# A gate's biases kept once per partition instead of once per token tile, in a transformer block with routed experts

## The chip, the cores and the metric

The kernel runs on one core of a Trainium2 chip, in one launch. The metric is the device time of that core in microseconds (us); lower is better. A core has five engines with queues of their own: TensorE (PE) for matrix products, VectorE (DVE), ScalarE (ACT), GpSimd (POOL) and SyncE (SP), which here only issues transfers. Sixteen DMA engines do the transfers. Engines wait for each other and for transfers through semaphores.

## The reference

The input x has 8 batch rows of 512 tokens with 128 features, all float32. A modulation made of a small condition c gives six vectors for each batch row (sa, ca, ga, sb, cb, gb), and two sublayers follow:

```
h = layernorm(x) * (1 + ca) + sa
x = x + ga * attention(h)        # 16 heads of 64, causal, biases on Q, K, V and O
h = layernorm(x) * (1 + cb) + sb
x = x + gb * experts(h)

experts(cur):                    # R = 4 rounds, E = 4 experts of width F = 512, the two best are used
    for r in range(R):
        logits = cur @ Wg[r] + bg[r]          # bg is 4 x 4
        vals, idx = top_k(logits, 2)
        w = softmax(vals); cw = w spread over the 4 experts
        hmid = gelu(cur @ W1[e] + b1[e])
        cur = cur + sum over e of cw[e] * (hmid @ W2[e] + b2[e])
    return cur
```

The change touches `bg`, 16 numbers (64 bytes), one row of four for each round.

## The kernel before, in words

All of it is written out by hand: each engine has its own program, with its order fixed in the code, and waits on counts of semaphores. Products in which both factors matter are split in a high and a low part of float32r and summed over three matmuls (L465 to L467 for projections, L649 to L651 and L664 to L666 for the experts).

**Attention** goes over 8 batch rows with 8 pairs of heads each, one pair a step. The table `ORDER` (L62) lists for every engine what it does in a step. For TensorE that is: the scores of the next pair (L521, 8 matmuls, which the profile counts as 16), the turning of probabilities into key-major form by transposes (L562), projections (L465 to L467), and last the values weighted by the probabilities of the pair before (L546, 16). Sets of four transposes for the norms (L587) and the gated result (L579) come once a row.

The turned probabilities come by two ways. Blocks off the first key tile are turned by TensorE (L562) and copied by VectorE and ScalarE (L909, L774). Those of the first key tile take another way: VectorE turns 32x32 blocks into the tile `blocks` (L918, L919), SP stores `blocks` in device memory (512 KB, L412), waits until that has landed, and reads it back in another arrangement into `pt0` with four transfers of 128 KB (L417). `values` on TensorE (L531) waits for those. VectorE may not write `blocks` again before the store has landed (L914). In its order L918 stands ahead of the key projection's bias, the copies of turned tiles and the reciprocals.

SP's program in the attention part is only this: `blocks_step(b, s)` (L407), eight times for a row, one after another. In the first batch row `load_experts(s)` (L394) is called behind each of these steps: W1 behind step 0 and W2 behind step 1 (1 MB each), Wg behind step 2 (8 KB, 512 pieces of 16 bytes from different places of device memory), and the biases behind step 3. These load four times the same 64 bytes for all 128 partitions, once for each token tile, since `bg_sb` is [128, 4 rounds, 4 tiles, 4 experts]:

```
for t in range(TILES):
    sp.dma_start(bg_sb[:, :, t, :], bg_d.partition_broadcast(P)).then_inc(ld_ffn, 16)
```

The target of each is four pieces of 16 bytes, 64 bytes apart, in every partition. W1, W2, Wg and the four bias loads all count on the semaphore `ld_ffn` (7 x 16 = 112). It is waited for behind row 0 by ScalarE (L799, L868), and behind attention by TensorE (L705), VectorE (L1208) and GpSimd (L1373).

**The expert part** treats two batch rows at a time, 8 units (row and expert) in each of the 4 rounds and 4 pairs of rows. Per unit TensorE makes the hidden layer (L649 to L651) and the second product (L664 to L666), ScalarE the gelu (L819) and the high part (L824), VectorE the low part (L1101) and the share (L1109), GpSimd the sum (L1327). The gate runs beside it, 32 times: `gates` (L1048) in pieces between the low parts. Part 1 makes the logits of 4 tiles x 4 experts (L1060), part 2 adds the biases of the round (L1063) and starts the comparisons (L1067, L1068), which read the logits with repeated indices; later pieces rank them. Here TensorE waits for little.

Of the kernel before, what the change touches and what calls it, by code (L numbers as in the profile page):

```python
# [11 lines left out]
P = 128  # L12
# [10 lines left out]
def adaln_block(nc, ins, out):  # L23
    x_d, qw_d, qb_d, kw_d, kb_d, vw_d, vb_d, ow_d, ob_d, wg_d, bg_d, w1_d, b1_d, w2_d, b2_d, c_d, wmod_d = ins
    B, S, D = x_d.shape
    H, _, DH = qw_d.shape
    R, _, E = wg_d.shape
    F = w1_d.shape[2]
    TILES = S // P
# [55 lines left out]
    with ExitStack() as whole:  # L85
        def sb(ctx, name, shape, dt=F32):
            return ctx.enter_context(nc.sbuf_tensor(name, shape, dt))

        def sem(name):
            return whole.enter_context(nc.semaphore(name))  # L90
# [7 lines left out]
        modT = sb(whole, "modT", [P, 6, B])  # L98
        biasT = sb(whole, "biasT", [P, 48])
        wg_sb = sb(whole, "wg_sb", [P, R * E])  # L100
        bg_sb = sb(whole, "bg_sb", [P, R, TILES, E])

        wg_all = sb(whole, "wg_all", [P, R, P], F32R)
        wg_now = sb(whole, "wg_now", [P, P], F32R)
# [21 lines left out]
        ld_ffn = sem("ld_ffn")  # L126
# [204 lines left out]
        dve_gate = sem("dve_gate")  # L331
# [23 lines left out]
        def loops(eng, body):  # L355


            body(0, 0, 0, True, False)
            with eng.Fori(0, PAIRED - 1) as pb:
                with eng.Fori(1, R - 1) as r:  # L360
                    body(pb, r, pb * R + r, False, False)
                body(pb, R - 1, pb * R + R - 1, False, True)
                body(pb + 1, 0, pb * R + R, True, False)
            with eng.Fori(1, R - 1) as r:
                body(PAIRED - 1, r, r + (PAIRED - 1) * R, False, False)
            body(PAIRED - 1, R - 1, PAIRED * R - 1, False, True)
# [5 lines left out]
        def _(sp):  # L372
# [21 lines left out]
            def load_experts(s):  # L394

                if s == 0:
                    sp.dma_start(w1_raw[:, :].rearrange("p (e f) -> p e f", e=E), w1_d.rearrange("e h f -> h e f")).then_inc(ld_ffn, 16)
                if s == 1:
                    sp.dma_start(w2_raw[:, :].rearrange("p (e c h) -> p e c h", e=E, c=FC),
                                 w2_d.rearrange("e (c p) h -> p e c h", p=P)).then_inc(ld_ffn, 16)  # L400
                if s == 2:
                    sp.dma_start(wg_sb[:, :].rearrange("p (r e) -> p r e", r=R), wg_d.rearrange("r h e -> h r e")).then_inc(ld_ffn, 16)
                if s == 3:
                    for t in range(TILES):
                        sp.dma_start(bg_sb[:, :, t, :], bg_d.partition_broadcast(P)).then_inc(ld_ffn, 16)

            def blocks_step(b, s):  # L407

# [11 lines left out]
            for s in range(PAIRS):  # L420
                blocks_step(0, s)
                load_experts(s)
# [40 lines left out]
        def _(pe):  # L463
# [238 lines left out]
                    if opening and n == 4:  # L702
                        turn_normal("h2", B - 1, ps[7])

            pe.wait_ge(ld_ffn, 16 * (3 + TILES))  # L705
            loops(pe, body)

            n, e, q = LAST, LAST % E, PAIRED * R - 1
# [20 lines left out]
        def _(act):  # L729
# [46 lines left out]
            def step(b, s):  # L776
                for part, i in ORDER["act"]:
                    if part == "scores" and there(scored(b, s)[0]):
                        exps(*scored(b, s), i)
                    if part == "rows" and s == H_SLOT and there(b + 1):  # L780
                        normed(b + 1)
                    if part == "turn" and there(b):
                        turned(b, s)
                    if part == "values" and there(weighted(b, s)[0]):
                        attended(*weighted(b, s))
                    if part == "items":
                        for what in items(b, s, i):
                            item(*what)
# [7 lines left out]
                step(-1, s)  # L796
            for s in range(PAIRS):
                step(0, s)
            act.wait_ge(ld_ffn, 16 * (3 + TILES))  # L799
            act.wait_ge(pool_wg, 1)  # L800
            by_row = wg_sb[:, :].rearrange("p (r e) -> p r e", e=E)
            wide = wg_all[:, :, :].rearrange("p r (a x) -> p r a x", x=32)
# [62 lines left out]

            load(0, 0)
            nc.scalar.copy(cur_hi[0][:, :], cur_all[:, 0:S]).then_inc(act_chi, 1)
            act.wait_ge(ld_ffn, 16 * (3 + TILES))  # L868
            for e in ACT_SPLITS:
                nc.scalar.copy(w1_hi[:, e, :], w1_raw[:, e * F:(e + 1) * F]).then_inc(ffn_act_whi, 1)  # L870
            for e in ACT_SPLITS:
# [7 lines left out]
        def _(dve):  # L879
# [168 lines left out]
            def gates(k, r, q, part):  # L1048
                base = (q * ROWS + k) * GATE
                by_j = logit[:, :, :].unsqueeze(2).to_broadcast([P, TILES, E, E])  # L1050
                by_e = logit[:, :, :].unsqueeze(3).to_broadcast([P, TILES, E, E])
                if part == 0:
                    dve.wait_ge(pe_gate, q * ROWS + k + 1)
                    for g in range(TILES):
                        rows = slice(32 * g, 32 * g + 32)
                        last = nc.vector.transpose(turned_logit[rows, :, :].rearrange("p t x -> p (t x)"), ps[6][rows, P * g:P * g + P])
                    last.then_inc(dve_gate, 1)
                if part == 1:
                    dve.wait_ge(dve_gate, base + 1)
                    nc.vector.tensor_tensor(logit[:, :, :], turned_logit[:, :, 0:E], turned_logit[:, :, E:2 * E], ALU.add).then_inc(dve_gate, 1)  # L1060
                if part == 2:
                    dve.wait_ge(dve_gate, base + 2)
                    nc.vector.tensor_tensor(logit[:, :, :], logit[:, :, :],  # L1063
                                            bg_sb[:, bass.ds(r, 1), :, :].rearrange("p r t e -> p (r t) e"), ALU.add).then_inc(dve_gate, 1)
                    dve.wait_ge(dve_gate, base + 3)

                    nc.vector.tensor_tensor(gt[:, :, :, :], by_j, by_e, ALU.is_gt).then_inc(dve_gate, 1)  # L1067
                    nc.vector.tensor_tensor(eq[:, :, :, :], by_j, by_e, ALU.is_equal).then_inc(dve_gate, 1)  # L1068
                if part == 3:
                    dve.wait_ge(dve_gate, base + 5)  # L1070
                    nc.vector.tensor_tensor(eq[:, :, :, :], eq[:, :, :, :],
                                            earlier[:, :, :].unsqueeze(1).to_broadcast([P, TILES, E, E]), ALU.mult).then_inc(dve_gate, 1)
                    dve.wait_ge(dve_gate, base + 6)
                    nc.vector.tensor_tensor(gt[:, :, :, :], gt[:, :, :, :], eq[:, :, :, :], ALU.add).then_inc(dve_gate, 1)
                if part == 4:
                    dve.wait_ge(dve_gate, base + 7)
                    nc.vector.tensor_reduce(rank[:, :, :], gt[:, :, :, :], AX_X, ALU.add).then_inc(dve_gate, 1)
                    dve.wait_ge(dve_gate, base + 8)
                    nc.vector.tensor_scalar(chosen[:, :, :], rank[:, :, :], 2.0, 0.5, ALU.is_lt, ALU.mult).then_inc(dve_gate, 1)
                if part == 5:  # L1080
                    dve.wait_ge(dve_gate, base + 9)
                    nc.vector.tensor_tensor(picked[:, :, :], logit[:, :, :], chosen[:, :, :], ALU.mult).then_inc(dve_gate, 1)
                    dve.wait_ge(dve_gate, base + 10)
                    nc.vector.tensor_reduce(pair_sum[:, :], picked[:, :, :], AX_X, ALU.add).then_inc(dve_gate, 1)
                    dve.wait_ge(dve_gate, base + 11)

                    nc.vector.scalar_tensor_tensor(out=gap[:, :, :], in0=pair_sum[:, :].unsqueeze(2).to_broadcast([P, TILES, E]),
                                                   scalar=-1.0, in1=logit[:, :, :], op0=ALU.mult, op1=ALU.add).then_inc(dve_gate, 1)
# [52 lines left out]
            def body(pb, r, q, first, last):  # L1141
                opening = first and not there(pb - 1)
                final = last and isinstance(pb, int)
                for n in range(UNITS):
                    if opening and n == 0:
                        gates(0, r, q, 0)
                        split_second_weights()
                        gates(0, r, q, 1)
                        gates(0, r, q, 2)
# [55 lines left out]
                    nc.vector.tensor_tensor(w2_lo[:, e, :, :], w2_raw[:, w].rearrange("p (c d) -> p c d", d=D),  # L1205
                                            w2_hi[:, e, :, :].bitcast(F32), ALU.subtract).then_inc(ffn_dve_wlo, 1)

            dve.wait_ge(ld_ffn, 16 * (3 + TILES))  # L1208
            dve.wait_ge(f_const, 2)
            nc.vector.memset(cw2[:, :], 0.0).then_inc(dve_waited, 1)  # L1210
            loops(dve, body)
# [23 lines left out]
        def _(pool):  # L1235
# [80 lines left out]
            def split_cur(k, q, src):  # L1316

                pool.sem_inc(pool_waited, 1)
                nc.gpsimd.tensor_scalar(cur_hi[k][:, :], src, 1.0, 1.0, ALU.mult, ALU.mult).then_inc(pool_chi, 1)
                pool.wait_ge(pool_chi, q * ROWS + k)  # L1320
                nc.gpsimd.tensor_tensor(cur_lo[k][:, :], src, cur_hi[k][:, :].bitcast(F32), ALU.subtract).then_inc(pool_clo, 1)
# [48 lines left out]
            round_weights(0)  # L1370
            pool.wait_ge(dve_item["h2"], 2)
            split_cur(1, 0, cur_all[:, S:2 * S])
            pool.wait_ge(ld_ffn, 16 * (3 + TILES))  # L1373
            for i, e in enumerate(POOL_SPLITS):
                w = slice(e * F, (e + 1) * F)
                split_weights(w1_raw[:, w], w1_hi[:, e, :], w1_lo[:, e, :], 2 * i + 1)
# [25 lines left out]
```

## Time and profile before

| | us |
|---|---|
| median of three runs | 1371.06 (1370.81 to 1371.28) |
| the profiled execution | 1367.77 |
| its span, from the first to the last instruction | 1365.8 |
| TensorE busy | 1318.9 |
| VectorE busy | 1039.5 |
| ScalarE busy | 1029.5 |
| GpSimd busy | 652.5 |
| mean granted clock of TensorE | 0.991 |

The span is that of one execution under the profiler; the attention part takes some 630 us of it, the expert part the rest. In the profile PE is a matmul, PEld a load of weights, SPq the queue of SyncE. "<-" behind an idle time names what ended it. Matmuls overlap, so that durations in a merged piece exceed the distance of their starts; distances of starts are what counts.

### The profile page before, as it was taken

What the parts mean: (1) busy time and instruction counts of PE and PEld (TensorE: products, weight loads), DVE (VectorE), ACT (ScalarE), POOL (GpSimd) and SP (SyncE); (2) the same over time, 40 slices, a digit from 0 to 9 for tenths busy, and PEclk for the clock granted to TensorE, in tenths of its full rate; (3) what the DMA queues carried; (4) which work ended last, traced back from release to release, by engine and by line L of the source; (5) the groups of instructions that cost most, each with busy time, mean ns of one, the idle gap of its engine ahead of it and who ended that gap; (6) DMA issues with size and microseconds to landing.
All of it is one profiled execution on the core that took longest, in us unless ns stands there. A gap on an engine that the chain in (4) does not pass through costs nothing.

```text
span 1365.8 us, 26980 instructions
## 1 busy us (share of the span) xinstructions
PE 1318.9 (97%) x6874; PEld 982.5 (72%) x6874; DVE 1039.5 (76%) x2938; ACT 1029.5 (75%) x2374; POOL 652.5 (48%) x891
## 2 busy tenths in 40 slices
PE   6969999999999999996999999999999999999998
PEld 4646666666666666654788888788887888888887
DVE  6848879787878888876777777777777777777776
ACT  5747777767777777774787888788887888887886
POOL 5646766677677667665333323233333333333332
PEclk9989999999999999998999999999999999999999
DMA  6523333333333333331111121111111110211011
GB/s 152 170 86 112 114 124 108 110 122 112 119 108 118 113 108 123 117 116 49 60 32 62 34 68 45 59 38 54 54 55 42 53 60 33 70 39 63 31 62 47
DMA packets 84029, 110.80 MB, mean 81 GB/s; under 512 B 18853, under 2 KB 57306, under 8 KB 83930
## 3 DMA queue, kind: packets, MB, share of 16 engines
q1 hardware_dynamic: 83786, 109.41, 24.7%
q14 instruction: 77, 0.63, 0.1%
q8 instruction: 22, 0.36, 0.1%
q10 hardware_dynamic: 144, 0.39, 0.1%
HBM read 73.86 MB, written 35.91 MB: 80 GB/s over the span
## 4 chain that ended last, share of the span: by engine, by line
PE 84%; DVE 5%; issue 4%; POOL 2%; DMA 2%; ACT 1%; SPq 1%; DVEq 0%; POOLq 0%; ACTq 0%
PE bank L546 10%; PE bank L521 9%; PE bank L649 8%; PE bank L651 8%; PE bank L666 8%; PE bank L650 8%; PE bank L665 8%; PE bank L664 8%; PE bank L562 5%; PE bank L465 4%; PE bank L467 4%; PE bank L466 4%; POOL prob L1263 2%; DMA prob_blocks<-blocks 1%; DVE norm L945 1%
## 5 line engine op out<-in xcount | busy, mean ns | idle before, releaser
L1101 DVE TENSOR_TENSOR hid_lo<-bank,hid_hi 128x512 fp32r<-128x512 f32 x512 | 344.4, 688 | 162.4 <-ACT hid_hi L824 158.4
L819 ACT ACTIVATE bank<-bank,biasT 128x512 f32<-128x512 f32 x512 | 342.4, 670 | 112.6 <-PE bank L651 109.6
L1327 POOL TENSOR_TENSOR cur<-cur,share 128x512 f32<-128x512 f32 x127 | 164.3, 1294 | 488.0 <-DVE share L1109 477.5
L1263 POOL TENSOR_SCALAR prob<-prob,rinv 128x256 f32<-128x256 f32 (+3 forms) x512 | 262.4, 536 | 181.8 <-DVE rinv L927 181.8
L763 ACT ACTIVATE prob<-neg_s,negmax 128x256 f32<-128x256 f32 (+3 forms) x512 | 281.5, 552 | 48.2 <-DVE negmax L902 47.7
L902 DVE CUSTOM_DVE_ANT_0 neg_s<-bank,mask 128x256 f32<-128x256 f32 (+3 forms) x512 | 220.1, 487 | 100.3 <-PE bank L521 95.4
L824 ACT CAST hid_hi<-bank 128x512 fp32r<-128x512 f32 x512 | 295.5, 614 | 0.0
L649 PE MATMUL bank<-cur_hi,w_hi 128*128 128x512 f32 x512 | 202.7, 396 | 4.8 <-DVE hid_lo L1101 4.2
L651 PE MATMUL bank<-cur_hi,w_lo 128*128 128x512 f32 x512 | 201.2, 393 | 0.0
L650 PE MATMUL bank<-cur_lo,w_hi 128*128 128x512 f32 x512 | 201.0, 393 | 0.0
L666 PE MATMUL bank<-hid_hi,w_lo 128*128 128x512 f32 x508 | 197.8, 389 | 0.0
L664 PE MATMUL bank<-hid_hi,w_hi 128*128 128x512 f32 x508 | 197.7, 389 | 0.0
L665 PE MATMUL bank<-hid_lo,w_hi 128*128 128x512 f32 x508 | 197.6, 389 | 0.0
L546 PE MATMUL bank<-pt,v_sb 128*64 128x512 f32 (+3 forms) x1024 | 154.1, 443 | 13.9 <-DMA pt<-prob_blocks 13.5
L521 PE MATMUL bank<-k_sb,q_sb 64*128 64x256 f32 (+3 forms) x1024 | 156.2, 444 | 2.3 <-DVE pt L909 1.4
L546 PEld LDWEIGHTS bank<-pt,v_sb 128*64 128x64 f32 x1024 | 69.3, 138 | 105.2 <-issue 95.4
L769 ACT ACTIVATE att<-bank,biasT 128x512 f32<-128x512 f32 x64 | 44.0, 687 | 123.0 <-PE bank L546 123.0
L649 PEld LDWEIGHTS bank<-cur_hi,w_hi 128*128 128x128 f32 x512 | 96.8, 189 | 30.6 <-DVE hid_lo L1101 6.1
L562 PEld LDWEIGHTS bank<-ident,prob 128*128 128x128 f32 x768 | 83.1, 141 | 46.1 <-issue 28.1
L651 PEld LDWEIGHTS bank<-cur_hi,w_lo 128*128 128x128 f32 x512 | 97.0, 190 | 21.0
L650 PEld LDWEIGHTS bank<-cur_lo,w_hi 128*128 128x128 f32 x512 | 97.0, 190 | 20.0
L665 PEld LDWEIGHTS bank<-hid_lo,w_hi 128*128 128x128 f32 x508 | 95.4, 188 | 19.8
(151 smaller groups left out, 1980.2 us busy)
## 6 DMA issues: line engine op xcount, KB each, us to landing
prob_blocks<-blocks SPq DMA_DIRECT2D x64, 512.0 KB, 2.6
pt<-prob_blocks SPq DMA_DIRECT2D x256, 128.0 KB, 2.9
cwb<-expert_weights SPq DMA_DIRECT2D x128, 256.0 KB, 3.7
expert_weights<-cwT SPq DMA_DIRECT2D x128, 2.0 KB
out_x<-x_sb SPq DMA_DIRECT2D x7, 256.0 KB, 2.4
w_raw<-in_L_ffn_W SPq DMA_DIRECT2D x1, 1024.0 KB, 5.6
prob<-in_L_attn_Q_w SPq DMA_DIRECT2D x1, 512.0 KB, 5.6
prob<-in_L_attn_K_w SPq DMA_DIRECT2D x1, 512.0 KB, 7.3
```

The costliest lines, as they stand in the source:

```text
L546: last = nc.tensor.matmul(ps[4][h * DH:(h + 1) * DH, j * P:S], v_sb[head * 2 // H][:, j, v], weights_of(pair, h, j), start=(j == 0), stop= ...
L649: nc.tensor.matmul(ps[c][:, :], w1_hi[:, e, w], cur_hi[k][:, :], start=True, stop=False)
L650: nc.tensor.matmul(ps[c][:, :], w1_hi[:, e, w], cur_lo[k][:, :], start=False, stop=False)
L651: nc.tensor.matmul(ps[c][:, :], w1_lo[:, e, w], cur_hi[k][:, :], start=False, stop=True).then_inc(pe_hid, 1)
L664: last = nc.tensor.matmul(y[:, :], w2_hi[:, e, c, :], hid_hi[n % 2][:, c, :], start=(c == 0), stop=False)
L665: last = nc.tensor.matmul(y[:, :], w2_hi[:, e, c, :], hid_lo[n % 2][:, c, :], start=False, stop=False)
L666: last = nc.tensor.matmul(y[:, :], w2_lo[:, e, c, :], hid_hi[n % 2][:, c, :], start=False, stop=(c == FC - 1))
L763: nc.scalar.activation(prob[:, head % 4, w], neg_s[i][:, h, :], ACT.Exp, scale=-1.0, bias=negmax[:, h, i:i + 1], accum_out=sums[:, head % ...
L819: nc.scalar.activation(ps[c][:, :], ps[c][:, :], ACT.Gelu_apprx_tanh, bias=biasT[:, b1:b1 + 1]).then_inc(act_hid, 1)
L824: nc.scalar.copy(hid_hi[n % 2][:, c, :], ps[c][:, :]).then_inc(act_hi, 1)
L1101: nc.vector.tensor_tensor(hid_lo[n % 2][:, c, :], ps[c][:, :], hid_hi[n % 2][:, c, :].bitcast(F32), ALU.subtract).then_inc(dve_lo, 1)
L1263: last = nc.gpsimd.tensor_scalar(prob[:, head, w], prob[:, head, w], rinv[:, head, i:i + 1], 1.0, ALU.mult, ALU.mult)
```

## The change

`bg_sb` loses its axis of tiles. The biases come with one transfer instead of four, the destination of which is 64 contiguous bytes in each partition. The addition reads the four biases of the round for each of the four tiles, by repeating them (a step of 0). The semaphore count that the engines wait for falls from 112 to 64.

```
-        bg_sb = sb(whole, "bg_sb", [P, R, TILES, E])
+        bg_sb = sb(whole, "bg_sb", [P, R, E])
...
                 if s == 3:
-                    for t in range(TILES):
-                        sp.dma_start(bg_sb[:, :, t, :], bg_d.partition_broadcast(P)).then_inc(ld_ffn, 16)
+                    sp.dma_start(bg_sb[:, :, :], bg_d.partition_broadcast(P)).then_inc(ld_ffn, 16)
...
-            pe.wait_ge(ld_ffn, 16 * (3 + TILES))
+            pe.wait_ge(ld_ffn, 16 * 4)
...
                     nc.vector.tensor_tensor(logit[:, :, :], logit[:, :, :],
-                                            bg_sb[:, bass.ds(r, 1), :, :].rearrange("p r t e -> p (r t) e"), ALU.add).then_inc(dve_gate, 1)
+                                            bg_sb[:, bass.ds(r, 1), :].to_broadcast([P, TILES, E]), ALU.add).then_inc(dve_gate, 1)
```

The wait is changed in the same way at L799, L868, L1208 and L1373.

## Rows read from the trace of the kernel before

**Rows 1.** The page: busy us of each engine; TensorE's granted clock in 40 slices.

```profile
PE 1318.9 (97%) x6874; PEld 982.5 (72%) x6874; DVE 1039.5 (76%) x2938; ACT 1029.5 (75%) x2374; POOL 652.5 (48%) x891
...
PEclk9989999999999999998999999999999999999999
```

**Rows 2.** Waits: engine, line, releaser: us in total, times, longest.

```profile
PE bank L546 <- DMA pt<-prob_blocks: 13.5, 2, 12.3
PE bank L649 <- DVE hid_lo L1101: 4.2, 3, 3.6
...
DVE hid_lo L1101 <- ACT hid_hi L824: 158.4, 216, 2.8
...
DVE blocks L918 <- issue: 9.8, 1, 9.8
```

**Rows 3.** Timeline of TensorE, 49 to 95 us: start, duration, what.

```profile
49.71 2.43 PE L521 MATMUL bank<-k_sb,q_sb 64*128 64x256 f32 x16
...
56.72 2.37 PE L546 MATMUL bank<-pt,v_sb 128*64 128x512 f32 x16 [0.36 <-DVE pt L909]
...
61.39 1.53 PE L562 MATMUL bank<-ident,prob 128*128 128x128 f32 x12
...
73.73 0.60 PE L587 MATMUL bank<-ident,norm 128*128 128x128 f32 x4
86.64 4.53 PE L546 MATMUL bank<-pt,v_sb 128*64 128x512 f32 x16 [12.32 <-DMA pt<-prob_blocks]
...
94.18 1.53 PE L562 MATMUL bank<-ident,prob 128*128 128x128 f32 x12
```

**Rows 4.** Busy time by windows; the last three numbers: clock, DMA share, GB/s.

```profile
86.64:94.18 7.54, 7.54 (x33) 3.67 (x33) 1.38 (x7) 2.29 (x7) 2.87 (x5) 0.61 0.27 76
...
79.00:80.00 1.00, 0.00 (x0) 0.00 (x0) 0.00 (x0) 0.00 (x0) 0.00 (x0) 0.50 0.34 120
```

**Rows 5.** Timeline of TensorE: the scores of two steps, eight steps apart.

```profile
137.78 2.43 PE L521 MATMUL bank<-k_sb,q_sb 64*128 64x256 f32 x16
...
211.21 2.43 PE L521 MATMUL bank<-k_sb,q_sb 64*128 64x256 f32 x16
```

**Rows 6.** The chain that ended last, 74 to 100 us: start, us, what.

```profile
64.78 17.26 DMA prob_blocks<-blocks
...
83.44 3.07 DMA pt<-prob_blocks
```

**Rows 7.** Timeline of SP's queue: start, time of the issue, what.

```profile
55.45 0.34 SPq L412 DMA_DIRECT2D prob_blocks<-blocks  x1
58.14 1.74 SPq L417 DMA_DIRECT2D pt<-prob_blocks  x4
...
82.11 1.75 SPq L417 DMA_DIRECT2D pt<-prob_blocks  x4
```

**Rows 8.** Everything that touches `bg_sb`: ns min/median/max, first and last start.

```profile
L1063 DVE TENSOR_TENSOR logit<-logit,bg_sb x32: 161/165/174, 636.2 to 1334.1; 128x16 f32<-128x16 f32 x32
L405 SPq DMA_DIRECT2D bg_sb<-in_L_ffn_bg x4: 434/507/508, 59.9 to 61.5; - x4
...
DMA to landing us min/median/max: 7.9/14.4/19.3
```

**Rows 9.** The DMA packets that moved from 64.8 to 77 us.

```profile
DMA packets 1337, 0.02 MB, mean 2 GB/s; under 512 B 1337, under 2 KB 1337, under 8 KB 1337
```

**Rows 10.** The DMA packets that moved from 55.0 to 55.5 us.

```profile
DMA packets 389, 0.04 MB, mean 83 GB/s; under 512 B 354, under 2 KB 389, under 8 KB 389
```

**Rows 11.** Busy time by windows, 638 to 646 us, columns as in rows 4.

```profile
638.00:646.00 8.00, 6.86 (x16) 4.80 (x17) 6.43 (x16) 3.46 (x8) 3.22 (x4) 0.57 0.00 1
```

**Rows 12.** Three VectorE lines: ns min/median/max, first and last start.

```profile
L1067 DVE TENSOR_TENSOR gt<-logit x32: 224/224/1178, 636.4 to 1334.3; 128x64 f32<-128x64 f32 x32
...
L1074 DVE TENSOR_TENSOR gt<-gt,eq x32: 224/226/541, 639.6 to 1338.7; 128x64 f32<-128x64 f32 x32
...
L1101 DVE TENSOR_TENSOR hid_lo<-bank,hid_hi x512: 676/691/694, 638.2 to 1357.4; 128x512 fp32r<-128x512 f32 x171
```

More of the change, by code:

```diff
@@ L798, in _ @@
                 step(0, s)
-            act.wait_ge(ld_ffn, 16 * (3 + TILES))
+            act.wait_ge(ld_ffn, 16 * 4)
             act.wait_ge(pool_wg, 1)
@@ L867, in _ @@
             nc.scalar.copy(cur_hi[0][:, :], cur_all[:, 0:S]).then_inc(act_chi, 1)
-            act.wait_ge(ld_ffn, 16 * (3 + TILES))
+            act.wait_ge(ld_ffn, 16 * 4)
             for e in ACT_SPLITS:
@@ L1206, in split_second_weights @@
                                             w2_hi[:, e, :, :].bitcast(F32), ALU.subtract).then_inc(ffn_dve_wlo, 1)
-            dve.wait_ge(ld_ffn, 16 * (3 + TILES))
+            dve.wait_ge(ld_ffn, 16 * 4)
             dve.wait_ge(f_const, 2)
@@ L1372, in _ @@
             split_cur(1, 0, cur_all[:, S:2 * S])
-            pool.wait_ge(ld_ffn, 16 * (3 + TILES))
+            pool.wait_ge(ld_ffn, 16 * 4)
             for i, e in enumerate(POOL_SPLITS):
```

## The prediction

> **What bounds the kernel now.** I began with the page. TensorE is busy for 1318.9 of the 1365.8 us of the span, so time can come only from stretches in which it stands still or runs at its lower clock; the clock row is at 9 or 10 tenths in all 40 slices but for dips to 8, one of them in the third slice, 68 to 102 us [rows 1]. The list of waits then names TensorE's one large wait: 12.3 us, once, in front of the matmuls that weight the values (L546), until a transfer into `pt0` has landed [rows 2]. The timeline places it. In an ordinary step the value matmuls start at 56.72 us, the scores follow them, and the turns start at 61.39: 4.67 us for the first two pieces. The transposes at 73.73 end at 74.33, and nothing runs until 86.64. Then the values start at 86.64 and the turns at 94.18: 7.54 us, or 2.87 us more than in the ordinary step [rows 3]. The granted clock says why: 0.61 on the mean of that stretch, after 12.3 us without a matmul; the level had fallen to 0.50 (1.2 GHz) by 79 us [rows 4]. The stall with its tail is 12.31 + 2.87 = 15.2 us.
>
> A second reading gives the same size. The scores piece at 137.78 us and the one eight steps later, at 211.21, are 73.43 us apart: one batch row. From 49.71 to 137.78, also eight steps, it is 88.07 us [rows 3, 5]. The excess is 14.64 us, and that first stretch has one set of four transposes (0.6 us, as the piece at 73.73 [rows 3]) less to do, since no row before it has to be normalised. So 15.2 us again.
>
> What held it is told by the chain of waits: the store of `blocks` issued at 64.78 us landed 17.26 us later; behind it SP issued the four reads back, which landed at 86.51 (83.44 + 3.07) [rows 6]. The store ten microseconds before went otherwise: issued at 55.45, and SP was past its wait at 58.14, 2.69 us later. The issue at 82.11 belongs to the late store [rows 7]. VectorE stood still too, 9.8 us in front of L918, which waits for the same store, and with it the work behind L918 in its order [rows 2].
>
> Between the two stores lie the four loads of the biases (L405), issued between 59.9 and 61.5 us and landing after 7.9 to 19.3 us [rows 8]. From 64.8 to 77 us all 1337 packets that moved were under 512 bytes: 110 a microsecond, 9.1 ns each, 2 GB/s, and none of them was one of the store's 4 KB rows [rows 9]. From 79 to 80 us the rate is 120 GB/s [rows 4]. The loads are the cause: each writes 16-byte pieces, 4 rounds x 128 partitions = 512, 2048 for the four, and 2048 x 9.1 ns = 18.7 us. The fourth landed at about 61.5 + 19.3 = 80.8, so they drained from about 62.1 on. The store stood behind them for nearly all of that.
>
> **The change, part by part.** *The load.* Three of four issues (0.5 us each [rows 8]) go from SP, which then waits anyway for the store at 64.78: worth nothing. The pieces fall from 2048 of 16 bytes to, as the contiguous destination allows, 128 of 64 bytes. What such a piece costs no row shows, so I bound it. Below: Wg's load also has 512 pieces of 16 bytes, but from different addresses, and 354 small packets moved in 0.5 us there, 1.4 ns each [rows 10]; 128 pieces in 0.2 us. Above: if a 64-byte piece costs four 16-byte ones, or if the transfer is still cut by round into 512 pieces, 512 x 9.1 ns = 4.7 us. I take 128 x 9.1 ns = 1.2 us, since source (always the same 64 bytes) and target are those of the old load. Started at about 62, the load ends at 62.2 to 66.7, most likely 63.2.
>
> The Trainium skill (DMA: Bandwidth & Descriptors, Measured) gives about 10.5 ns a packet as the floor of small transfers, which would make it an estimated 1.3 us; the bias load agrees, Wg's load, at 1.4 ns, does not.
>
> *The store and what waits for it.* Landing 2.7 us after 64.78 it is in at 67.5, and the read back follows 4.4 us after it (82.11 to 86.51 [rows 6, 7]), at 71.9. TensorE is ready for it at 74.33, so 2.4 us are spare. Even the upper bound fits: store data would start under 1 us after 64.78, at about 65.7, and a queue that is empty at 66.7 delays it by 1 us. VectorE needs the store for the next L918; it waited 9.8 us until the store was in, at 82.1, so from 72.3, with 4.8 us to spare [rows 2, 7]. Both covers hold at either end of the bound. So all 12.31 us go, and with no standstill the clock has no reason to fall: another 2.87 us.
>
> *What is late next.* Nothing that I see: the eight steps from 137.78 repeat the ordinary pace with no large wait, and the step there is as long as the one at 56.72. What comes free later is only moved earlier by 15.2 us as a whole. One thing can change with the shift: at the opening of the expert part TensorE runs at a mean clock of 0.57 for 8 us [rows 11], where one wait for a low part takes 3.6 us [rows 2]. That costs up to 8 x 0.43 = 3.4 us, and where it falls may depend on when the part begins. I take no change, and 3 us either way for the range.
>
> *The addition.* 32 instructions of 165 ns [rows 8] now read the biases with a repeated index. Operands read so stand in the trace: the comparison L1067, both operands repeated, takes 224 ns, and the plain addition L1074 of the same 128x64 takes 226 [rows 12]. So 32 x 0; between -10 and +10 ns each it is 0.3 us on VectorE, which in the expert part waits 158.4 us for ScalarE [rows 2]. If that cover were missing it would still be 0.3 us. The five other waits only count to 64 instead of 112; all lie behind the eight steps of the first batch row, long after the load is in. The tensors behind `bg_sb` move down by 192 bytes in each partition; no row prices that. The nearest, L1101 over two buffers at different addresses, spans 676 to 694 ns [rows 12], with TensorE waiting for it hardly at all, so I take zero, and under 1 us for the range.
>
> **The sum.** The profiled execution took 1367.8 us, 2.0 more than its span; 1367.8 - 12.3 - 2.9 = 1352.6. The median of the runs shown, 1371.1, lies 3.3 above the profiled one; against it the forecast is 1371.1 - 15.2 = 1355.9. A part of that 3.3 may be time that the stall takes without the profiler, which I leave to the range.
>
> **The rivals.** *A remainder of the stall* (0.05). The single transfer drains for half as long as the four, about 9.4 us, past 68.1, the latest at which the store may start (65.7 plus the 2.4 to spare). Then TensorE stands for 62.1 + 9.4 - 68.1 = 3.4 us, and the clock may still fall, for 2.9, of which I put in half: 1371.1 - 15.2 + 3.4 + 1.5 = 1360.8. For it: no row shows a 64-byte piece. Against: it needs 73 ns a piece, eight times the old one's.
>
> *Nothing changes* (0.04). If the new transfer lies on one of the 16 DMA engines, its 128 pieces come one after another. In the old loads, if they were spread, each engine had 128 pieces in 18.7 us, 146 ns apart; one engine with 128 pieces at that pace takes the same 18.7 us, and the store waits for its share there: 1371. So it would if the change didn't do what it says, the four loads not being what the store waited for. Against: not one packet of the store moved until 77, so all engines were held, not one [rows 4, 9], and the new transfer has the same 128 partitions on its outside. The Trainium skill (DMA: Bandwidth & Descriptors, Why a DMA increments its semaphore by 16 and not by 1) has the number of engines follow from the outermost dimension of both sides, and 128 there gives 16; no run here shows it for this shape.
>
> *Slower* (0.03). The same single engine, but a piece priced by its bytes: 4 x 146 = 584 ns, 75 us for the load. The store then lands 56 us later than now, and the time is about 1427. It decides from 146 ns a piece on: below, time is won, above, lost.
>
> **How the numbers follow.** The full gain has 0.88, since stall, cause and cover are each in the rows; the others 0.05, 0.04 and 0.03. Its own range is 1355.9 with 3 us for the clock at the opening and some tenths for the rest, 1352.5 to 1359.5; with 0.88 in it, it need not reach the others. A change within 0.2%, 2.7 us, can't be told from none. Faster: 0.88 + 0.05 = 0.93; same 0.04; slower 0.03.
>
> **What would show it.** After the change: one L405 issue with a landing of 3 to 5 us; the store of about 64.8 us landing within 2.6 to 4 us; no wait over 2 us in front of L546; the clock at 1.00 from 60 to 100 us; 73 to 74 us from the scores piece at 49.7 to the one eight steps on. The additions stay at 165 ns. I am wrong if the store is still late (the pieces or the engines were misjudged), or if the stall is gone but the end hasn't moved by 15 us: then another wait, or the clock at the opening, took it.

## The result, and the profile after

The kernel after takes 1355.20 us in the median of four runs (1354.70 to 1357.53), the kernel before 1370.93 in four (1369.43 to 1371.28). The ratio is 0.9894 with a 95% interval from 0.9881 to 0.9908: 14.5 us, or 12.6 to 16.3. The forecast was 1355.9 us, 1352.5 to 1359.5 (a gain of 15.2 us). After's profiled execution took 1355.21 us.

The page of the kernel after, in the parts that answer to [rows 1]. Line numbers behind L404 are one lower than before.

```profile
span 1353.1 us, 26977 instructions
...
PE 1316.4 (97%) x6874; PEld 981.2 (73%) x6874; DVE 1039.5 (77%) x2938; ACT 1029.9 (76%) x2374; POOL 652.3 (48%) x891
...
PEclk9999999999999999998999999999999999999999
```

The work of the engines is what it was; TensorE's busy time fell by 2.5 us, mostly since its value and scores matmuls no longer run at the lower clock after the stall. The early dip of the clock is gone, the one around the opening of the expert part is still there.

All that touches `bg_sb` (answers to [rows 8]), and TensorE's longest wait (to [rows 2]):

```profile
L1062 DVE TENSOR_TENSOR logit<-logit,bg_sb x32: 162/165/175, 623.5 to 1321.4; 128x16 f32<-128x16 f32 x32
L404 SPq DMA_DIRECT2D bg_sb<-in_L_ffn_bg x1: 432/432/432, 60.6 to 60.6; - x1
...
DMA to landing us min/median/max: 2.9/2.9/2.9
```

```profile
PE bank L648 <- DVE hid_lo L1100: 6.2, 4, 5.2
```

The addition takes 165 ns, as before. The load lands 2.9 us after its issue, where the last of the four took 19.3. The wait in front of the value matmuls is no longer among the long ones. SP's queue and TensorE's timeline show the same place as [rows 7] and [rows 3] did:

```profile
60.58 0.43 SPq L404 DMA_DIRECT2D bg_sb<-in_L_ffn_bg  x1
65.61 0.34 SPq L411 DMA_DIRECT2D prob_blocks<-blocks  x1
68.31 1.74 SPq L416 DMA_DIRECT2D pt<-prob_blocks  x4
```

```profile
50.30 2.43 PE L520 MATMUL bank<-k_sb,q_sb 64*128 64x256 f32 x16
...
57.56 2.38 PE L545 MATMUL bank<-pt,v_sb 128*64 128x512 f32 x16 [0.59 <-DMA pt<-prob_blocks]
...
74.57 0.60 PE L586 MATMUL bank<-ident,norm 128*128 128x128 f32 x4
75.10 2.37 PE L545 MATMUL bank<-pt,v_sb 128*64 128x512 f32 x16
...
79.76 1.53 PE L561 MATMUL bank<-ident,prob 128*128 128x128 f32 x12
```

The store is through 2.70 us after its issue, where it took 17.26 [rows 6]. The values follow the transposes at once, and values and scores take 4.66 us (75.10 to 79.76) where they took 7.54.

**Where the span's difference stands.** The two profiled executions differ by 12.7 us in span (1365.8 - 1353.1), less than the 15.2 of the sum. The same pieces laid side by side tell where the rest went. The values at 56.72 before start at 57.56 after: 0.84 us of delay ahead of the place of the change. Those at 99.11 start at 84.69, 14.42 earlier (15.2 - 0.84). The value pieces of the last two steps started at 617.98 and 624.19 before, and start at 603.73 and 610.63 after: 14.25 and 13.56 earlier. The gate's first matmul stood at 630.31 and stands at 617.64: 12.67 earlier, and so it stays to the end. So 1.6 us go between 604 and 618 us, in the timeline of the kernel after:

```profile
603.73 2.37 PE L545 MATMUL bank<-pt,v_sb 128*64 128x512 f32 x16
609.05 0.79 PE L464 MATMUL bank<-att_hi,wo_hi 128*128 128x512 f32 x1 [2.94 <-POOL att_lo L1271]
...
610.63 3.27 PE L545 MATMUL bank<-pt,v_sb 128*64 128x512 f32 x16
617.64 0.47 PE L634 MATMUL bank<-cur_hi,wg_now 128*128 128x512 f32 x1 [3.74 <-POOL wg_now L1366]
...
626.37 0.76 PE L648 MATMUL bank<-cur_hi,w_hi 128*128 128x512 f32 x1 [5.20 <-DVE hid_lo L1100]
```

And in that of the kernel before:

```profile
623.29 0.50 PE L465 MATMUL bank<-att_hi,wo_hi 128*128 128x512 f32 x1 [2.94 <-POOL att_lo L1272]
...
624.19 2.38 PE L546 MATMUL bank<-pt,v_sb 128*64 128x512 f32 x16
630.31 0.47 PE L635 MATMUL bank<-cur_hi,wg_now 128*128 128x512 f32 x1 [3.75 <-POOL wg_now L1367]
...
639.04 0.76 PE L649 MATMUL bank<-cur_hi,w_hi 128*128 128x512 f32 x1 [3.60 <-DVE hid_lo L1101]
```

The same wait of 2.94 us stands in both, but before, the projection behind it took 0.50 us and the values 2.38. After, they take 0.79 and 3.27: the clock has fallen to 0.50 by the end of the wait, which before it did only some ten microseconds later, behind the gate's first matmuls. There it had cost nothing, since the matmuls that it slowed stood ahead of a wait for `hid_lo` in any case: that wait was 3.60 us before and is 5.20 after, and the matmul behind it (639.04 before, 626.37 after) is 12.67 us earlier, as the gate is. So the dip has moved from a place with cover to one without. The forecast named a dip that may move, with 3 us either way, but in the expert part and not at the end of attention.

### The profile page after: what moved, and what is told of

Its sections match the earlier page's. It is cut to its first block, busy times and chain, and to the rows that moved or that the text cites. A ratio compares the mean times of both kernels' runs of the same rounds, so it can differ in the third digit from the quotient of the medians.

```text
span 1353.1 us, 26977 instructions
## 1 busy us (share of the span) xinstructions
PE 1316.4 (97%) x6874; PEld 981.2 (73%) x6874; DVE 1039.5 (77%) x2938; ACT 1029.9 (76%) x2374; POOL 652.3 (48%) x891
## 4 chain that ended last, share of the span: by engine, by line
PE 85%; DVE 6%; issue 4%; DMA 1%; POOL 1%; ACT 1%; SPq 1%; DVEq 0%; POOLq 0%; ACTq 0%
PE bank L520 10%; PE bank L545 9%; PE bank L648 8%; PE bank L650 8%; PE bank L665 8%; PE bank L663 8%; PE bank L664 8%; PE bank L649 8%; PE bank L561 5%; PE bank L464 4%; PE bank L466 4%; PE bank L465 4%; DVE norm L944 1%; POOL prob L1262 1%; DMA prob_blocks<-blocks 1%
## 5 line engine op out<-in xcount | busy, mean ns | idle before, releaser
L665 PEld LDWEIGHTS bank<-hid_hi,w_lo 128*128 128x128 f32 x508 | 95.3, 188 | 19.9
```

What stands on the lines that cost most here:

```text
L665: last = nc.tensor.matmul(y[:, :], w2_lo[:, e, c, :], hid_hi[n % 2][:, c, :], start=False, stop=(c == FC - 1))
```

## The experiments

One theory and several rivals stood against each other at the start. Mine: the reads of one address take 9.1 ns each, and a store that waits for 2048 of them stalls the kernel. The rivals: the addition or the addresses of the tensors carry part of the gain; small pieces in strided targets are slow wherever they come from; it is the number of loads, the queue or the DMA engine. The ratios below are to runs of the kernel before on the same chip, whose medians were 1368.74 us for the first four experiments, 1368.23 for the next four and 1369.08 for the last three. They lie 2 to 3 us under the 1371.1 from which the expected times were worked out, so a measured time some 2 us under an expected one says nothing; the ratios and the stalls do.

**1. The addition alone.** The four loads stay; the addition reads tile 0 of `bg_sb` for all four.

```
-  bg_sb[:, bass.ds(r, 1), :, :].rearrange("p r t e -> p (r t) e"), ALU.add)
+  bg_sb[:, bass.ds(r, 1), 0, :].to_broadcast([P, TILES, E]), ALU.add)
```

> The four loads of the biases stay as before; only the addition reads the first tile's biases with a step of 0. If the load is the whole of the gain (my theory), the stall of 12.3 us stays, the addition stays at 165 ns and the time is that of the kernel before, 1371 within 2 us. If the addition or its repeated operand carries part of the gain, the time falls by more than 3 us with the stall still there.

Measured: 1368.07 us, ratio 0.9999 (0.9989 to 1.0008). The waits and the addition in its trace:

```profile
PE bank L546 <- DMA pt<-prob_blocks: 13.7, 3, 12.0
```

```profile
L1063 DVE TENSOR_TENSOR logit<-logit,bg_sb x32: 162/165/175, 636.5 to 1334.5; 128x16 f32<-128x16 f32 x32
```

The stall is there, the addition costs what it did, and the time has not moved. The load is the whole of the gain that can be measured (the interval leaves room for 1.5 us).

**2. One load into the old layout.** 512 pieces of 16 bytes, and every tensor at its old address.

```
-                    for t in range(TILES):
+                    for t in range(1):
                         sp.dma_start(bg_sb[:, :, t, :], bg_d.partition_broadcast(P)).then_inc(ld_ffn, 16)
```

(the addition as in 1, and the waits count to 64)

> One load instead of four, but into the old layout: 512 pieces of 16 bytes in place of 128 of 64, and no tensor moves its address. By my theory (9.1 ns a piece) it drains in 4.7 us, lands 5 to 8 us after its issue and delays the store by 1 us at most, inside the 2.4 us to spare: no stall, 1355 within 2.5 us. If the contiguous pieces, or the 192 bytes by which the other tensors move, matter for the gain, some of the 15 us is missing here: a time above 1359.

Measured: 1353.46 us, ratio 0.9895 (0.9878 to 0.9911), no stall. What the load did, and the store behind it:

```profile
DMA to landing us min/median/max: 6.4/6.4/6.4
```

```profile
64.66 0.34 SPq L412 DMA_DIRECT2D prob_blocks<-blocks  x1
67.47 1.74 SPq L417 DMA_DIRECT2D pt<-prob_blocks  x4
```

The load lands after 6.4 us and not 2.9, but ahead of the store, and that is all. The contiguous pieces and the moved tensors bring nothing that a measurement can tell here; three loads fewer bring all.

**3. Two such loads**, 1024 pieces (`range(2)`, the waits to 80).

> Two loads into the old layout, 1024 pieces of 16 bytes: 9.4 us of drain at 9.1 ns a piece, to about 71.5 us. The store then starts some 3.4 us later than its deadline: TensorE stands for 2.5 to 4.5 us before the value matmuls, and the time is 1358 to 1362, depending on whether the clock falls. A rival, that the stall belongs to having several loads in flight and not to the number of pieces, expects most of the 12 us (over 1366) or none.

Measured: 1356.53 us, ratio 0.9911 (0.9891 to 0.9931).

```profile
65.94 2.37 PE L546 MATMUL bank<-pt,v_sb 128*64 128x512 f32 x16
...
77.08 2.37 PE L546 MATMUL bank<-pt,v_sb 128*64 128x512 f32 x16 [2.44 <-DMA pt<-prob_blocks]
```

The stall is now 2.44 us instead of 12.3, just under the 2.5 to 4.5 expected, and the matmuls behind it run at full clock (2.37 us). 12.2 us are won; the time lies 1.5 us under the 1358 to 1362 expected, which is within what the lower level of the kernel before explains. From two runs the interval (0.9891 to 0.9931) overlaps with that of experiment 2, so it is the stall in the trace, and not the time, that tells the two apart. With 512, 1024 and 2048 pieces the stall is 0, 2.4 and 12.3 us: nothing until the spare time is used up, then some 9.6 ns for every further piece (9.9 us for 1024). The stall follows the number of pieces, not the fact that several loads are in flight.

**4. The same pieces from different addresses.** To the kernel after four loads are added, of the gate's weights, into a tile `extra` of [P, R, TILES, E] that nobody reads.

```
                     sp.dma_start(bg_sb[:, :, :], bg_d.partition_broadcast(P)).then_inc(ld_ffn, 16)
+                    for t in range(4):
+                        sp.dma_start(extra[:, :, t, :], wg_d.rearrange("r h e -> h r e")).then_inc(ld_ffn, 16)
```

> The kernel after, with four more loads behind that of the biases: the same 2048 pieces of 16 bytes into the same kind of target, but each partition reads its own place (the weights of the gate, 8 KB). If a piece costs 9.1 ns because all read the same 64 bytes, these drain at the rate of 1.4 ns, in 3 us, and no stall appears: 1355 to 1357. If small pieces in strided targets cost 9.1 ns wherever they come from, the stall of 12 us is back and the time is about 1371.

Measured: 1354.86 us, ratio 0.9899 (0.9879 to 0.9919), no stall. The four extra loads, and the DMA packets from 62 to 63 us:

```profile
L407 SPq DMA_DIRECT2D extra<-in_L_ffn_Wg x4: 435/507/507, 60.4 to 62.0; - x4
...
DMA to landing us min/median/max: 1.9/2.3/2.4
```

```profile
DMA packets 1410, 0.02 MB, mean 24 GB/s; under 512 B 1410, under 2 KB 1410, under 8 KB 1410
```

2048 pieces of 16 bytes in strided targets again, and each load lands in 1.9 to 2.4 us: 1410 packets in a microsecond, 0.7 ns each, against 9.1 in [rows 9]. Of what a piece is, only the source differs. This is the run that settles it: what takes 9 ns is not a small piece but a read of the place that all the others read too.

**5. Larger pieces from the same address.** The load of the kernel after, eight times: `for t in range(7)` behind it, into `extra[:, t, :, :]`, 64 contiguous bytes each.

> The kernel after, with its load done eight times (seven into a tile that nobody reads): 1024 pieces of 64 bytes from the same address, and eight issues of 0.43 us. Priced by the piece, 9.1 ns, they drain in 9.4 us as the two strided loads do, and the stall is 2.5 to 4.5 us. Priced by bytes (36 ns for 64 bytes) it takes 37 us and the stall is over 25 us. Cheaper than a 16-byte piece: no stall.

Measured: 1357.85 us, ratio 0.9930 (0.9907 to 0.9952).

```profile
77.97 4.53 PE L548 MATMUL bank<-pt,v_sb 128*64 128x512 f32 x16 [3.20 <-DMA pt<-prob_blocks]
...
85.34 1.53 PE L564 MATMUL bank<-ident,prob 128*128 128x128 f32 x12
```

And the DMA packets from 64 to 70 us:

```profile
DMA packets 716, 0.04 MB, mean 7 GB/s; under 512 B 716, under 2 KB 716, under 8 KB 716
```

1024 pieces of 64 bytes stall TensorE for 3.20 us, 1024 of 16 bytes for 2.44, so the price is one by the piece and not by the byte. 716 packets in 6 us are 8.4 ns each, at 7 GB/s instead of 2. Here the clock did fall: values and scores take 7.37 us, 2.7 more than in an ordinary step. 15.2 - 3.2 - 2.7 = 9.3 us is what should be left of the gain, and 9.6 is (0.7% of 1368.23, with an interval from 6.6 to 12.7).

**6. Four addresses.** As 4, but all partitions read the same four places, 2 KB apart: the source is `wg_d[:, 0, :].partition_broadcast(P)`.

> The kernel after, with four more loads of 512 pieces of 16 bytes, all partitions reading the same four places, 2 KB apart in device memory. If it is one address that serves one read in 9.1 ns, four places give four times the rate: 4.7 us of drain and no stall, about 1355. If any broadcast of few bytes to all partitions runs at 9.1 ns a piece, the drain is 18.7 us and the stall is back, about 1371. Between the two if the places share something.

Measured: 1354.31 us, ratio 0.9897 (0.9868 to 0.9926), a wait of 0.40 us before the values. The DMA packets from 63 to 67 us:

```profile
DMA packets 1640, 0.03 MB, mean 7 GB/s; under 512 B 1640, under 2 KB 1640, under 8 KB 1640
```

2.4 ns a packet, just under four times the rate of [rows 9]: if the four places are read equally often, each is read every 9.8 ns. In the kernel before, too, a load reads four addresses, 16 bytes apart, and there the four together give one read in 9.1 ns. So 16 bytes apart counts as one place and 2 KB apart as four; where between the two the limit lies, and what part of the memory sets it, no run here shows.

**7. The old loads from another queue.** ScalarE issues them behind its step 2; the first is issued at 50.1 us.

```
+                if s == 2:
+                    for t in range(TILES):
+                        act.dma_start(bg_sb[:, :, t, :], bg_d.partition_broadcast(P)).then_inc(ld_bg, 16)
```

> The kernel before, with its four loads issued from ScalarE's queue behind its step 2 instead of from SP's; pieces and address as before. If the store waits because it stands behind the 2048 pieces in the same queue, another queue lets it pass: it lands in 3 to 6 us and the stall is gone or under 2 us, about 1356. If the DMA engines themselves or the memory are held, the store is late as before: a stall of about 12 us, about 1371. ScalarE's four issues cost it 2 us, which it has to spare.

Measured: 1373.13 us, ratio 1.0036 (1.0021 to 1.0052), slower than before. SP's four reads, the values behind them, and the DMA packets from 54 to 58 us (q10 is ScalarE's queue, q1 would be SP's):

```profile
52.11 6.22 SPq L417 DMA_DIRECT2D pt<-prob_blocks  x4
```

```profile
72.45 3.97 PE L546 MATMUL bank<-pt,v_sb 128*64 128x512 f32 x16 [15.83 <-DMA pt<-prob_blocks]
```

```profile
DMA packets 431, 0.01 MB, mean 2 GB/s; under 512 B 431, under 2 KB 431, under 8 KB 431
...
q10 hardware_dynamic: 431, 0.01, 4.8%
```

SP's reads of 1 KB rows were issued from 52.1 us on, in another queue than the biases, three of the four by 53.4 us (they landed 10.0 us or more after their issue), and from 54 to 58 us not one of their packets moved: 108 small ones a microsecond, as in [rows 9], all of ScalarE's queue. Later, from 60 to 64 us, both kinds moved side by side, the large ones slowly: 62 GB/s in all. The fourth issue alone took 4.9 us instead of 0.4, and ScalarE's four took 3.4 us and not the 2 expected. So it isn't the order within SP's queue that holds the other transfers up; what both queues share is held. That the stall is longer than before has, as I read it, a reason of its own: the loads come ten microseconds earlier, upon a read back with less to spare. Of the difference to the kernel before, therefore, nothing is to be read about queues; the rows on the packets are the evidence.

**8. 127 partitions and one.** The load of the kernel after, cut in two.

```
-                    sp.dma_start(bg_sb[:, :, :], bg_d.partition_broadcast(P)).then_inc(ld_ffn, 16)
+                    sp.dma_start(bg_sb[0:127, :, :], bg_d.partition_broadcast(127)).then_inc(ld_ffn, 16)
+                    sp.dma_start(bg_sb[127:128, :, :], bg_d.partition_broadcast(1)).then_inc(ld_ffn, 16)
```

> The kernel after, with the load of the biases cut into one of 127 partitions and one of a single partition, which by the Trainium skill's rule for the number of engines puts 127 pieces on one DMA engine. If one engine takes 146 ns a piece, as my rival had it, the load lands after 19 us and the stall of 12 us is back, about 1371. If the pieces are limited by their common address alone (9.1 ns each), it lands in 3 to 4 us and the time stays at 1355.

Measured: 1353.63 us, ratio 0.9892 (0.9863 to 0.9921), no stall. The two issues, and the packets from 62.5 to 63 us:

```profile
60.31 0.29 SPq L404 DMA_DIRECT2D bg_sb<-in_L_ffn_bg  x1
60.64 1.32 SPq L405 DMA_DIRECT2D bg_sb<-in_L_ffn_bg  x1
```

```profile
DMA packets 36, 0.00 MB, mean 4 GB/s; under 512 B 36, under 2 KB 36, under 8 KB 36
```

From 63 us on none moves: the load is through some 2.5 us behind its issue, 20 ns a piece at most. If its 127 pieces did stand on one engine, as was expected and no view shows, then 146 ns a piece, on which two rivals of the forecast stood, is not what an engine needs for a piece but 16 times 9.1. The issue behind this load took 1.32 us; experiment 11 takes that up.

**9. The old loads, one behind each of the steps 3 to 6.** Layout, pieces and addition are those of the kernel before.

```
                 load_experts(s)
+                if 3 <= s < 3 + TILES:
+                    sp.dma_start(bg_sb[:, :, s - 3, :], bg_d.partition_broadcast(P)).then_inc(ld_ffn, 16)
```

> The kernel before with its four loads of 512 pieces, one behind each of the steps 3 to 6 instead of four behind step 3. Every load drains in 4.7 us and the store of the next step comes 5 us or more after its issue, with 2.4 us to spare, so my account expects no stall over 1 us and the time of the kernel after, within 2 us of 1355. If four loads cost what they cost wherever they stand, the time stays near 1369.

Measured: 1356.56 us, ratio 0.9907 (0.9890 to 0.9924).

```profile
L421 SPq DMA_DIRECT2D bg_sb<-in_L_ffn_bg x4: 421/433/433, 61.5 to 91.1; - x4
...
DMA to landing us min/median/max: 6.3/6.3/6.4
```

```profile
PE bank L545 <- DMA pt<-prob_blocks: 2.6, 4, 0.9
```

All 2048 pieces are read, and no wait for `pt0` is longer than 0.9 us. Some 12.7 us are won without changing the layout, by giving each load a step's spare time; its interval overlaps with that of the kernel after.

**10. The kernel after again**, beside 9 and 11.

> The kernel after once more, beside the others of this call: a ratio to the kernel before between 0.988 and 0.991. The full 15.2 us of the forecast would be 0.9889; the 14.5 us measured so far are 0.9894.

Measured: 1354.64 us, ratio 0.9893 (0.9877 to 0.9910), the same as the first time.

**11. The old loads, each cut into 127 partitions and one**: `bg_sb[0:127, :, t, :]` four times, then `bg_sb[127:128, :, t, :]` four times.

> The kernel before with each of its four loads cut into 127 partitions and one, so that (by the Trainium skill's rule for the number of engines) 2032 pieces stand on one DMA engine and the other fifteen are free. If the common address sets 9.1 ns a piece, they drain in about 19 us as before; the rows of the store on the other engines move at once after 64.8 us, but its share on that engine is late, so the stall of 12 us stays, about 1369. If one engine alone is slower than 9.1 ns a piece, the stall is longer, above 1375.

Measured: 1371.34 us, ratio 1.0017 (1.0006 to 1.0027). SP's queue, the single issues (ns min/median/max) and the values:

```profile
60.74 14.67 SPq L405 DMA_DIRECT2D bg_sb<-in_L_ffn_bg  x4
75.46 6.60 SPq L407 DMA_DIRECT2D bg_sb<-in_L_ffn_bg  x4
82.18 0.37 SPq L414 DMA_DIRECT2D prob_blocks<-blocks  x1
```

```profile
L405 SPq DMA_DIRECT2D bg_sb<-in_L_ffn_bg x4: 291/4732/4782, 60.7 to 70.6; - x4
```

```profile
L407 SPq DMA_DIRECT2D bg_sb<-in_L_ffn_bg x4: 573/602/4697, 75.5 to 81.5; - x4
```

```profile
89.41 4.54 PE L548 MATMUL bank<-pt,v_sb 128*64 128x512 f32 x16 [14.44 <-DMA pt<-prob_blocks]
```

The total is near what was expected, but not in the way that was: the store was not split between free engines and a busy one, it was not even issued before 82.18 us. The first issue took 0.29 us, the three behind it 4.7 to 4.8 us each instead of 0.5, and so did the first of the small ones (4.70): SP stands in the issue behind such a load for as long as that load drains, as it did for 1.32 us in experiment 8. 508 pieces in 4.7 us are 9.3 ns each, the rate of [rows 9] again, with the pieces in a shape that the Trainium skill (DMA: Bandwidth & Descriptors, Why a DMA increments its semaphore by 16 and not by 1) puts on one engine. No view names the engine. That SP is held behind these loads and not behind those of 128 partitions shows that the two shapes are treated differently; that it is a matter of one engine against sixteen rests on the page. Nor is the holding peculiar to this shape: in experiment 7 SP stood for 4.9 us in the issue of a read of 32 partitions.

## Why the prediction was right

**The stall and its tail.** Forecast 12.3 + 2.9 = 15.2 us. The wait is gone, the two pieces are back at 4.66 us, and the kernel at 99 us of the trace before stands 14.42 us earlier, with 0.84 us lost ahead of the stall. The start of that stretch varies from run to run: the values of that step stood at 56.72 us in the trace before, at 57.35 in experiment 1, which has the same loads, and at 56.61 in experiment 2. The other signs named in the forecast are there: the clock is at 1.00 from 60 to 100 us, no wait for `pt0` is longer than 0.8 us, and from the scores at 50.30 us to those eight steps on, at 123.39, it is 73.09 us.

**The cause.** Right in that the loads of the biases held the store back (experiments 1, 2 and 3), and in that the single place they read is what makes them slow. The forecast only used the place as a reason for taking 9.1 ns for the new piece; experiments 4, 5 and 6 made it the cause.

**The new load.** Forecast 1.2 us of drain, bounds 0.2 to 4.7, no piece of the store delayed. It landed 2.9 us after its issue, a tenth under the 3 to 5 expected. The upper bound was tried in experiment 2, and was hidden as worked out. The 9.1 ns hold for 64 bytes nearly as for 16 (8.4 in experiment 5). That they lie near the 10.5 ns a packet that the forecast took from the Trainium skill (DMA: Bandwidth & Descriptors, Measured) as a floor of small transfers is chance: the packets of experiment 4 are as small and moved at 0.7 ns.

**The spare time.** Forecast 2.4 us, so that the store might start at 68.1. With 1024 pieces, drained at about 71.5 by the forecast's own sum, 3.4 us of stall were to be expected; there were 2.44 and 3.20 in the two runs. The sum was off by under a microsecond.

**The addition, the issues, the addresses.** Forecast zero; experiments 1 and 2 leave room for no more than the 0.1% and 0.2% of their intervals.

**The clock at the opening.** Forecast no change, 3 us either way. Of the profiled execution's missing 2.5 us (15.2 less 12.7), 1.6 were lost here. The mean clock in the 10 us ahead of the gate's first matmul, in the trace of the kernel after and in that of experiment 4, which carries the same change and 2048 pieces more:

```profile
607.64:617.64 10.00, 4.85 (x19) 2.15 (x20) 1.87 (x2) 3.69 (x8) 4.00 (x6) 0.83 0.08 20
```

```profile
605.45:615.45 10.00, 3.32 (x21) 1.57 (x20) 1.87 (x2) 4.38 (x9) 4.61 (x6) 1.00 0.17 52
```

Experiment 4 keeps the full clock there, and its gate starts 14.9 us before that of the kernel before. But it is the exception. The kernel after in its second trace (experiment 10):

```profile
608.77 0.50 PE L464 MATMUL bank<-att_hi,wo_hi 128*128 128x512 f32 x1 [2.94 <-POOL att_lo L1271]
...
609.66 4.07 PE L545 MATMUL bank<-pt,v_sb 128*64 128x512 f32 x16
617.47 0.76 PE L634 MATMUL bank<-cur_hi,wg_now 128*128 128x512 f32 x1 [3.74 <-POOL wg_now L1366]
```

From the values that start at 99.11 us in the trace before to the gate's first matmul it is 531.2 us there and in experiment 1, which stands within 0.3 us of it, and 531.4 in experiment 4. The two traces of the kernel after take 533.0 and 532.9 for the same work (84.69 to 617.64; 84.61 to 617.47), and the eight other shifted ones 532.2 to 533.5, those of experiments 7 and 11 among them, in which the shift is the other way. So this cost has nothing to do with what the load does, but it isn't bare chance either: where the work is moved, by 2 us or by 15, the dip nearly always falls where it costs, and in the two traces that aren't moved it falls where it costs nothing. Two traces are few to call that a rule. Over the runs together 14.5 us are won, 0.7 short of the sum, and the interval holds the 15.2; the dip may be the reason, and how much of the 0.7 is chance stays open.

**The rivals.** The single engine at 146 ns a piece, on which "nothing changes" and "slower" were built, had its price wrong: it took the pace of one of sixteen engines that share a limit for that engine's own. Experiment 11 shows 9.3 ns on what should be one engine, and the 127 pieces of experiment 8 were through in 2.5 us. They were rightly given little, but for the reason that the shape spreads over all engines, which no run shows, and not for this one. The remainder of the stall needed 73 ns a piece of 64 bytes; experiment 5 has 8.4. That no packet of the store moved until 77 us was read as a sign that all engines were held; experiment 7, in which another queue's transfers stood still as well for four microseconds, fits that.

## What to carry to other kernels

A broadcast of a few bytes to all partitions is a hot spot: its price is the number of reads of the one place, so keep such a constant once per partition, let the compute instruction repeat it, and look for what is queued behind it. A load of 8 KB with a median landing of 14.4 us [rows 8], where that of Wg, of the same size, took 3.0, is worth more attention than the megabyte of W1 that landed in 5.6. Where the pieces can't be fewer, a step's spare time between two loads hides them (experiment 9); another queue alone doesn't (experiment 7).

## What the runs showed of the hardware that was not expected

- Pieces read from one place of 64 bytes moved at 9.1 ns each, 16 or 64 bytes long; from four places at 2.4 ns; each partition from its own 16 bytes at 0.7 ns. In the shape that should stand on one DMA engine it was 9.3 ns.
- While they moved, other transfers stood still for microseconds, on the same queue (64.8 to 77 us of the kernel before) and on another (54 to 58 us in experiment 7), and then moved slowly beside them.
- Behind a load of 127 partitions with 508 pieces the next issue of the same queue took 4.7 us, behind one of 128 partitions with 512 pieces 0.5 us.
- After a standstill of 2.44 us TensorE went on at full clock, after one of 3.20 us at half. But one of 2.94 us at the end of attention was followed by full clock in the trace before and by half in that after, and one of 3.74 us before the gate by full clock in the first trace of the kernel after and by half in its second. So the length of the wait alone doesn't tell.
